# Rotary products of the second latent unit before the first scores, and the first expert unit's transfers on three queues

**Trace summary.** The page is one execution under the profiler, slowest core; times in us unless marked ns, Lnnn a source line. Parts: engine busy times, 40 slices in busy tenths (PEclk is TensorE's granted clock), DMA queues, the critical chain, the costliest instruction groups (busy, mean ns, idle before and its releaser), DMA issues.

```text
span 871.0 us, 25386 instructions; the slowest of 8 cores (867.2 to 871.0 us)
## 1 busy us (share of the span) xinstructions
PE 825.1 (95%) x10054; PEld 592.4 (68%) x10054; DVE 574.8 (66%) x1643; ACT 516.0 (59%) x955; POOL 302.8 (35%) x375
## 2 busy tenths in 40 slices
PE   7998898999999999999999999999999999999995
PEld 3455576888885547888885558788844588887552
DVE  3348535886873678987774587876546877764466
ACT  2433446777745566777755666776655667664542
POOL 0003403555530144555510244553212544531011
PEclk9999999999999999999999999999999999998998
DMA  6894405344320033443500143434001335340000
GB/s 159 194 295 153 113 3 139 105 105 119 96 75 2 12 81 89 110 110 101 132 18 1 29 109 82 120 92 131 10 1 52 86 90 133 91 119 2 0 1 12
DMA packets 71652, 73.38 MB, mean 84 GB/s; under 512 B 9222, under 2 KB 68486, under 8 KB 71278
## 3 DMA queue, kind: packets, MB, share of 16 engines
q1 hardware_dynamic: 68798, 70.12, 30.4%
q10 hardware_dynamic: 1584, 1.25, 0.6%
q0 software_dynamic: 1152, 0.38, 0.2%
HBM read 16.45 MB, written 0.99 MB: 20 GB/s over the span
## 4 chain that ended last, share of the span: by engine, by line
PE 65%; DVE 15%; issue 10%; POOL 4%; ACT 2%; DMA 2%; SPq 1%; ACTq 0%; DVEq 0%; POOLq 0%
PE psum L867 12%; PE psum L924 11%; PE psum L578 8%; PE psum L481 6%; PE psum L606 6%; PE psum L523 5%; DVE neg_max L1278 4%; PE psum L558 4%; PE psum L540 4%; PE psum L587 3%; DVE st L1254 3%; POOL rstd L1649 3%; DVE z_tok L1268 2%; PE psum L601 2%; PE psum L593 1%
## 5 line engine op out<-in xcount | busy, mean ns | idle before, releaser
L966 ACT ACTIVATE probs<-psum 121x484 f32<-121x484 f32 x288 | 150.1, 573 | 140.6 <-PE psum L578 118.8
L1278 DVE TENSOR_REDUCE neg_max<-psum 121x8 bf16<-121x968 f32 x144 | 167.2, 1161 | 49.3 <-PE psum L523 37.0
L1649 POOL TENSOR_TENSOR rstd<-veps,minus_half 121x4 f32<-121x4 f32 x64 | 64.6, 1010 | 253.9 <-DVE veps L1263 253.7
L1183 ACT ACTIVATE h1T<-psum,ecols 128x484 f32<-128x484 f32 x128 | 84.1, 663 | 86.9 <-PE psum L867 82.2
L924 PE MATMUL psum<-h1T,w 128*128 128x484 f32 x256 | 123.6, 569 | 0.0
L867 PE MATMUL psum<-x1T,w 128*128 128x484 f32 x256 | 123.6, 571 | 0.0
L540 PE MATMUL psum<-q_stack,k_stack 96*128 96x121 bf16 (+1 forms) x1152 | 109.8, 217 | 0.0
L558 PE MATMUL psum<-ident_b,neg_max 121*128 121x121 bf16 x1104 | 105.4, 218 | 0.2
L523 PE MATMUL psum<-k_stack,q_stack 96*128 96x121 bf16 (+1 forms) x1152 | 87.1, 218 | 16.8 <-DVE neg_max L1278 10.0
L523 PEld LDWEIGHTS psum<-k_stack,q_stack 96*128 96x128 bf16 (+1 forms) x1152 | 69.6, 98 | 47.1 <-issue 24.1
L578 PE MATMUL psum<-probs,v_one 121*32 121x121 f32 x2304 | 88.7, 271 | 0.0
(11 more groups left out here) (178 smaller groups left out, 1373.1 us busy)
## 6 DMA issues: line engine op xcount, KB each, us to landing
q_stack<-q_part SPq DMA_DIRECT2D x216, 121.0 KB, 2.4
k_stack<-k_part SPq DMA_DIRECT2D x207, 121.0 KB, 2.4
x1T<-in_x SPq DMA_DIRECT2D x15, 468.8 KB, 4.8
w<-in_w SPq DMA_DIRECT2D x2, 2048.0 KB, 15.4
k_stack<-k_part ACTq DMA_DIRECT2D x9, 121.0 KB, 3.9
out<-acc SPq DMA_DIRECT2D x3, 242.0 KB
wo<-in_wo SPq DMA_DIRECT2D x1, 512.0 KB, 5.5
bo_rows<-in_bo_rows SPq DMA_DIRECT2D x1, 512.0 KB, 7.1
```

The source lines that it names most:

```text
L966: act.activation(probs[b % 2][0:T, half * C:(half + 1) * C], psum[0:T, 2 + half, 0:C], ACT.Exp, scale=MLA_SCALE if unit == 0 else EXP_SCAL ...
L1183: act.activation(h1T[:, c * C:(c + 1) * C], bank(c), ACT.Gelu, bias=ecol(f"bf1_{c}", e)).then_inc(gelu1_done.sem, 1)
L1278: dve.tensor_reduce(neg_max[b % 2][0:T, :].rearrange("p (a h) -> p a h", a=2), psum[0:T, 0:2, 0:C].rearrange("p a (h k) -> p a h k", h=HG) ...
L1649: pool.tensor_tensor(dst[0:T, 0:m], src[0:T, 0:m], minus_half[0:T, 0:m], ALU.pow).then_inc(rstd_sig.sem, 1)
```

**Starting point.**

| | before |
|---|---|
| median of 3 runs | 876.11 us |
| the profiled execution | 872.83 us |
| its span, slowest core | 871.0 us |
| spans of the 8 cores | 867.2 to 871.0 us |
| TensorE busy | 825.1 us, 95% of the span |
| VectorE, ScalarE, GpSimd busy | 574.8, 516.0, 302.8 us |

**Computes.**

```python
h = tok(x)                       # windowed projection, relu, batch norm over all (b, t)
h = h + attn(layernorm(h))       # latent attention, 8 heads, causal, with rotary parts
h = h + ffn(layernorm(h))        # 8 experts, top-2 gate

# attn, per head: queries and keys are a projected and a rotary part side by side
q = concat([Q, rope(cq @ W_qr)]); k = concat([K, rope(x @ W_kr)])
attn = softmax(where(mask, q @ k.T * scale, min)); out = attn @ v

# _expert(x): its own attention, then two gelu layers, for all 8 experts
q, k, v = split(x @ Wqkv.T + bqkv)
ctx = softmax(q * scale @ k.T) @ v @ Wo.T + bo
x = ln(x + ctx); h = gelu(gelu(x @ W1.T + bf1) @ W2.T + bf2); return ln(x + h)
```

**Patch.** On TensorE, `a_rope(1)`, the rotary products of (1, 0), stands where the `idle_turns(4, 2)` were, ahead of the first `score_max`, and `a_v(1)` comes one step earlier. VectorE does `rest` of the key side ahead of the first row maximum, `a_rotate(1)` right after it, and `r_lows(1)`, which GpSimd did. ScalarE does `r_tops(1)` ahead of the first `exps`. GpSimd issues each part of (1, 0)'s rotary key rows when it is ready and no longer waits for the low part first.

For (0, 1), the 6 key transfers were 3 on SyncE (top) and 3 on ScalarE (mid, low); now GpSimd issues the 3 top ones, with a semaphore of their own, ScalarE the 2 mid ones and SyncE the low one. VectorE does `rest` and `low` of its query side, which GpSimd did. `proj_v(0, 0, 5)`, its values, moves on TensorE behind its first `score_max`, and `v_evac` on ScalarE behind the parts of (0, 2). VectorE does `rest` of (0, 2)'s key side ahead of the first row maximum of (0, 1).

```diff
@@ -212,7 +212,8 @@
 
 
         rotary_in = Signal("rotary_in", 16 * len(PAIRS))
-        first_rotary_k, later_rotary_k = (ctx.enter_context(nc.semaphore(n)) for n in ("first_rotary_k", "later_rotary_k"))
+        first_rotary_k, later_rotary_k, first_expert_k = (
+            ctx.enter_context(nc.semaphore(n)) for n in ("first_rotary_k", "later_rotary_k", "first_expert_k"))
         (hbn_done, h_out, hbnT_done, z0_done, z0T_done, x0T_done,
          catT_done,
          catT_out, mla_v, rope_proj, rope_mul, rotary_done, r_top, r_rest, r_mid, r_low,
@@ -313,6 +314,11 @@
 
             return stacking * (len(earlier(q, unit)) + 1)
 
+        def k_count(q, unit):
+
+            by_gpsimd = sum(pair[1] == 0 for pair in PAIRS) if parity(q, unit) == 0 and place(q, unit) >= place(0, 1) else 0
+            return stack_count(q, unit) - 16 * by_gpsimd
+
         def dve_masks(q, unit, b):
 
             return unit == 0 and q >= EARLY and b < G - 1
@@ -412,7 +418,7 @@
                          (1, k_part, k_stack, (k_top, k_mid, k_low), k_in))
                 for part in range(3):
                     for side, parts, stack, ready, arrived in sides:
-                        if side and (q, unit) == (0, 0) or side and part and (q, unit) == (0, 1):
+                        if side and ((q, unit) == (0, 0) or (q, unit) == (0, 1) and part < 2):
                             continue
                         sp.wait_ge(ready[part].sem, ready[part].to(through(q, unit)))
                         sp.nop(nofuse=True)
@@ -511,7 +517,9 @@
                 par, mla, n = parity(q, unit), unit == 0, rows_of(unit)
                 if b == 0:
                     pe.wait_ge(q_in[par].sem, q_in[par].to(stack_count(q, unit)))
-                    pe.wait_ge(k_in[par].sem, k_in[par].to(stack_count(q, unit)))
+                    pe.wait_ge(k_in[par].sem, k_in[par].to(k_count(q, unit)))
+                    if (q, unit) == (0, 1):
+                        pe.wait_ge(first_expert_k, 16 * 3)
                     if mla:
                         pe.wait_ge(rotary_in.sem, rotary_in.at(q, rotary_in.n))
                         if q == 0:
@@ -712,11 +720,10 @@
                 a_q(1, 5)
                 pe.wait_ge(k_top.sem, k_top.to(through(0, 0)))
                 a_k(1, 7)
-                idle_turns(4, 2)
+                pe.wait_ge(v_out.sem, v_out.to(through(0, 0)))
+                a_rope(1)
                 pe.wait_ge(bias_done, 1)
                 score_max(*steps[0])
-                pe.wait_ge(v_out.sem, v_out.to(through(0, 0)))
-                a_rope(1)
                 for i, step in enumerate(steps):
                     if i + 1 < len(steps):
                         score_max(*steps[i + 1])
@@ -726,7 +733,7 @@
                     if i == 7:
                         a_xT(0, 5)
                     scores_by_key(*step)
-                    if i == 1:
+                    if i == 0:
                         pe.wait_ge(rope_mul.sem, rope_mul.at(1, 1))
                         a_v(1)
                     if i == 2:
@@ -741,7 +748,6 @@
                         weigh(*steps[i - 1])
                 weigh(*steps[-2])
                 weigh(*steps[-1])
-                proj_v(0, 0, 5)
                 pe.wait_ge(q_top.sem, q_top.to(through(0, 1)))
                 proj_q(0, 1, 6)
                 pe.wait_ge(k_top.sem, k_top.to(through(0, 1)))
@@ -750,6 +756,7 @@
                 pe.wait_ge(max_done.sem, max_done.to(len(steps)))
                 idle_turns(6, 0)
                 score_max(*steps_of((0, 1))[0])
+                proj_v(0, 0, 5)
                 pe.wait_ge(q_top.sem, q_top.to(through(0, 2)))
                 pe.wait_ge(k_top.sem, k_top.to(through(0, 2)))
 
@@ -988,7 +995,11 @@
                 act.activation(left[:, :], bank(i), ACT.Identity, bias=qk_bias(unit, side))
 
 
-                act.wait_ge(arrived[par].sem, arrived[par].to(stack_count(q, unit) - stacking))
+                if earlier(q, unit):
+                    before = ORDER[earlier(q, unit)[-1]]
+                    act.wait_ge(arrived[par].sem, arrived[par].to((k_count if side else stack_count)(*before)))
+                    if side and before == (0, 1):
+                        act.wait_ge(first_expert_k, 16 * 3)
                 act.activation(parts[par][0][:, :], bank(i), ACT.Identity,
                                bias=qk_bias(unit, side)).then_inc(done.sem, 1)
 
@@ -1093,10 +1104,10 @@
                 for i, step in enumerate(steps):
                     if i == 7:
                         a_xT_out(0, 5)
+                    if i == 0:
+                        r_tops(1)
                     exps(*step)
                     if i == 0:
-                        r_tops(1)
-                    if i == 1:
                         r_mids(1)
                         a_v_out(1)
                     if i:
@@ -1107,12 +1118,11 @@
                 mid(0, 1, 1)
                 reciprocals(*steps[-1])
                 stack_k(1, 1)
-                v_evac(0, 0, 5)
-                stack_k(1, 2)
                 top(0, 2, 0, 6)
                 top(0, 2, 1, 4)
                 mid(0, 2, 0)
                 mid(0, 2, 1)
+                v_evac(0, 0, 5)
 
             def turn(q, ahead, more_turns):
 
@@ -1414,29 +1424,32 @@
                     half = const["bo_rows"][:, i * 4 * D:(i + 1) * 4 * D]
                     m = dve.tensor_tensor(half, psum[:, i, :], half, ALU.add)
                 m.then_inc(bias_done, 1)
+                rest(dve, 1, 0, 1)
                 row_max(*steps[0])
-                rest(dve, 1, 0, 1)
+                a_rotate(1)
                 for i in range(len(steps)):
                     if i + 1 < len(steps):
                         row_max(*steps[i + 1])
                     if i == 0:
+                        a_r_rest(1)
                         low(dve, 1, 0, 1)
-                        a_rotate(1)
                     if i == 1:
-                        a_r_rest(1)
+                        r_lows(dve, 1)
                     if i == 6:
                         a_norm2_out(0)
                     if i and i % 2 == 0:
                         norm_ctx(*steps[i - 1])
                     if i == 5:
                         a_norm2(0, 6)
+                rest(dve, 0, 1, 0)
                 rest(dve, 0, 1, 1)
+                low(dve, 0, 1, 0)
                 low(dve, 0, 1, 1)
                 norm_ctx(*steps[-1])
                 a_norm2(1, 7)
+                rest(dve, 0, 2, 1)
                 one, two = steps_of((0, 1))[:2]
                 row_max(*one)
-                rest(dve, 0, 2, 1)
                 low(dve, 0, 2, 1)
                 row_max(*two)
 
@@ -1661,11 +1674,11 @@
                 arrived = later_rotary_k if n else first_rotary_k
                 if n > 1:
                     pool.wait_ge(b_done.sem, b_done.to(G * through(0 if n == 2 else n - 1, 0)))
-                if n:
+                if n > 1:
                     pool.wait_ge(r_low.sem, r_low.at(n, 1))
                 for part, ready in enumerate((r_top, r_mid, r_low)):
-                    if n == 0:
-                        pool.wait_ge(ready.sem, ready.at(0, 1))
+                    if n < 2:
+                        pool.wait_ge(ready.sem, ready.at(n, 1))
                     for i, pair in enumerate(PAIRS):
                         if pair[1] == part:
                             pool.dma_start(k_stack[parity(n, 0)][STACK + i:STACK_R:len(PAIRS), 0:H * C],
@@ -1683,11 +1696,14 @@
                 rotary_k(0)
                 rest(pool, 1, 0, 0)
                 low(pool, 1, 0, 0)
-                r_lows(pool, 1)
                 rotary_k(1)
                 ahead_power(0, 3)
-                rest(pool, 0, 1, 0)
-                low(pool, 0, 1, 0)
+                pool.wait_ge(k_top.sem, k_top.to(through(0, 1)))
+                pool.wait_ge(b_done.sem, b_done.to(steps_before(0, 1)))
+                for i, pair in enumerate(PAIRS):
+                    if pair[1] == 0:
+                        pool.dma_start(k_stack[0][i:STACK:len(PAIRS), 0:H * C],
+                                       k_part[0][0][:, :]).then_inc(first_expert_k, 16)
                 rest(pool, 0, 2, 0)
                 ahead_power(1, 3)
                 low(pool, 0, 2, 0)
```

**Predicted.** TensorE is busy 95% of the span, so time is to be had only where it waits or runs slowly. 2.7 + 1.3 + 1.7 = 5.7 us, less 0.7, gives 5.0 us: 871.1 us, range 868.3 to 874.8.

**After the run.** Change in run time: -0.63%.

| | before | changed |
|---|---|---|
| median | 877.48 us (4 runs) | 870.35 us (4 runs, 869.54 to 870.93) |
| ratio | | 0.9937, 95% interval 0.991 to 0.9964 |
| profiled execution, span of its slowest core | 872.83, 871.0 us | 870.5, 868.7 us |
| mean span of the 8 cores | 869.35 us | 866.39 us |

At the 876.11 us of the table before, the ratio is 5.5 us less, interval 3.2 to 7.9.

A forecast was written before the change was run, and what follows sets the result against it.

The forecast's parts named there:

- The wait for the rotary keys: Before the second latent unit's first score product: key and query transfers land earlier, giving 2.7 us of the 3.47 us wait.
- Products in the place of dummy ones cost nothing: Ahead of the first scores: the rotary products replace 1.89 us of dummy products and cost nothing.
- the rotation delays the second row maximum by about 0.5 us without harm: On VectorE: the rotation delays the second row maximum by about 0.5 us, which the later steps take up.
- the way to slower: Behind first scores: TensorE idles, clock halves; moved work delays first steps; 2 us more than transfers give, 878.0 us; slower 0.04.
- The expert unit's transfers on three queues: Before the first expert unit: its last transfer goes out about 2 us earlier, landing about 137.4 for 138.71, 1.3 us gained.
- Half clock: Behind both waits: half clock loses 1.7 us of each stretch; shorter waits spare half, 1.7 us of 3.4.
- Later waits absorb 0.7 us: After the summed gains: later waits absorb some of the 5.7 us, so 0.7 us is taken off.

**Why the prediction was right in time and wrong on the expert unit.**

The main cause of the measured gain is the second latent unit's rotary rows, which reach its first scores earlier. With that half of the change alone the kernel took 0.9953 of the time before (0.9937 to 0.9969), 4.1 us; the whole change took 0.9937 (0.991 to 0.9964), 5.5 us. The two intervals overlap, so the times alone leave open whether the other half gave anything. From the first score product to the fifth expert step's the whole change saves 4.33 us on the mean of the cores and the rotary half alone 3.76.

**The wait for the rotary keys: 2.7 us forecast, right in the wait, and one gain left out.** The forecast let GpSimd issue its six transfers part by part and SyncE's six query transfers become the last. Measured, the stretch from the first latent unit's first score product to the second's fell from 16.07 to 13.32 us, 2.75 less; on the cores that kept full clock and issued in time it is 12.62, 3.45 less. Of these 3.45 us the wait itself gives 2.6 (3.5 us of idle time became 0.93), as forecast; the other 0.84 are TensorE being through with the work ahead of it sooner, after 11.69 us and not 12.53, 0.42 by the second step, now that no rotary products stand between the first two, and 0.42 more over the next two, in which the values' products moved one step forward. The forecast put that at nothing. Half clock on three cores and later transfers on two took 0.7 off the mean again, so that the mean comes so near to 2.7 is chance. SyncE does issue last, until 106.45 us on the core whose second unit starts at 108.03, and GpSimd's last transfer went out at 103.79. Two causes share the gain: with GpSimd's wait alone taken out of the old kernel the stretch was 14.79 us and the kernel took 0.9982 of the time before (0.9963 to 1.0002); with everything of the change but that wait kept it was about 13.5 at full clock, and the kernel took 0.9975 (0.9954 to 0.9996).

**Products in the place of dummy ones cost nothing, and the rotation delays the second row maximum by about 0.5 us without harm: right that it cost nothing there, but not whole.** The rotary products now run in 1.82 us where 1.89 us of dummy ones ran, and the second step starts 0.42 us sooner because nothing stands between the first two. But the wait of 1.26 us for the first row maximum is now bare. Three of eight cores of the changed kernel ran part of the next stretch at half clock (0.66 granted over 10 us on one of them), which cost 0.6 to 2.0 us each. In the four profiled kernels that have this wait bare, 8 of 32 cores did, and none of the 32 in the four kernels where products stand in it. That was named as part of the way to slower, and it happened, at a smaller price. With six dummy products in the wait all eight cores stayed at full clock, and the stretch from the second to the fifth step was 10.41 us in place of 11.06. The time of that kernel, 0.9943 (0.9921 to 0.9966), is not to be told from the changed kernel's.

**The expert unit's transfers on three queues: 1.3 us forecast, wrong.** This is the step that failed. The forecast took SyncE's issuing as the limit, let the last transfers go out about 2 us earlier and took only part of that back for crowded DMA engines: 137.4 for 138.71. From the second latent unit's last step to the first expert product the kernel took 17.19 us before and 17.51 after, 0.32 longer. The last of the twelve transfers was issued 1.1 to 1.3 us earlier and not 2, and it took 5.0 to 5.9 us to land where it had taken 3.7 to 3.9, so it landed no sooner on the even-numbered cores and about 0.6 us later on the odd ones. The issuing was a limit only at first: on one core before the change the DMA engines' mean busy share was 0.70 to 0.74 from 131 to 134 us, but 0.98 to 1.13 in each microsecond from 134 to 139, at 219 to 292 GB/s, so by the time the last transfers went out the engines were full. With the keys put back on two queues and all else changed, the stretch was 17.15 us and the time the same (0.9948, 0.9923 to 0.9973). With only the first expert unit's part of the change the mean span was 870.7 us against 869.4 before, so no shorter.

The Trainium skill has the rule, in DMA: Bandwidth & Descriptors, section "Issuing engines are not separate DMA queues": DMAs started by ScalarE, SyncE and GpSimd run on the same 16 DMA engines and interleave, and spreading them saves only the time of issuing. By that rule, the trace agrees: on one core, the same in both kernels, 1.3 us of issuing was saved, and landing took 1.3 us longer.

**Half clock: 1.7 us given back, right in size.** The forecast counted half of two stretches. Measured are 0.95 us less in the three steps behind the second unit's start and 1.03 less in the first two expert steps, 1.98 in all, and the scores of neither stretch wait for transfers. Over the 7 us behind the second unit's first product the granted clock was 0.76 or 0.77 on seven of eight cores before and on one after, 1.00 on the others; over the 7 us behind the first expert product 0.76 on all eight before (7.24 to 7.42 us for the two steps) and on four after, the other four taking 5.72 or 5.73. The first goes with the shorter wait: over the eight profiled kernels 20 of 27 cores that stood idle for 2.25 us or more ahead of the second unit ran part of its first steps at half clock, and one of the 37 that stood idle for 2.01 us or less. For the second, the values' products now fill the wait for the row maximum (1.35 us of idle time before, 0.43 or less after). Over the same eight kernels 23 of 24 cores with that wait bare fell to half clock around the first expert steps and 20 of 40 with it filled, so filling it goes with fewer falls but does not prevent them: with the expert unit's part alone it is filled too, six of eight cores fell, and 0.11 us was saved. The 0.95 belong to the rotary half, which alone saved 1.04 there; the 1.03 came with neither half alone, and which cores keep their clock there stays open.

In TensorE: Matmul & The Clock Gate, Part 1: The HAM clock gate, the Trainium skill says "the default state is throttled, and activity releases the throttle". By that rule the trace agrees: half clock stood behind idle time on TensorE, and behind the wait for the first row maximum no core had it once six products nobody reads filled that wait.

**Later waits absorb 0.7 us: wrong, and small.** From the fifth expert step to the end the kernel took 715.06 us before and 714.78 after; nothing was absorbed. That the sum came out so near was partly luck, because errors of opposite sign met: the expert unit's 1.3 us became a loss of 0.3, against which stand these 0.7 and 0.3 more of clock. The stretches add to 4.6 us on the mean of the cores, the forecast was 5.0, and the ratio says 5.5 (3.2 to 7.9), with only three executions of the kernel before behind it.

**What to carry to other kernels.**

When a first product waits for data of a chain, look for the point in the chain where an engine waits for the last part before it passes on the first, and for a slot of dummy work ahead of it that the chain's own products could fill. Before spreading transfers over more queues, read the DMA busy share in the microseconds they need, the last ones above all: at a share near 1, earlier issue here only made each land later. Work that is moved out of a short wait leaves the wait bare, and here the clock then fell on some cores (8 of 32), so look at all cores and not only at the slowest.

**What the runs showed of the hardware.**

Three queues in place of two made the last of twelve transfers of 121 KB take 5.0 to 5.9 us to land in place of 3.6 to 4.0, and most on the odd-numbered cores: there the stretch from the last latent step to the first expert product was 17.73 to 17.96 us and on the even ones 17.14 to 17.24, while with two queues all cores took 17.00 to 17.33. Why odd and even cores differ was not tried.

Eight cores that run the same program are not in the same clock state at the same place: in the changed kernel the first two expert steps took 5.72 or 5.73 us on the four even cores, 6.77 or 6.78 on three odd ones and 7.31 on the fourth. Behind the bare wait for the first row maximum, of 1.26 us on every core, the clock fell on 8 of the 16 even-numbered cores of four profiled kernels and on none of the 16 odd ones. Each kernel was profiled in one execution.
